# Value matmuls right behind the scores, in two attention layers of a four-part block

**Profiler page.** The page is one execution under the profiler, slowest core; times in us unless marked ns, Lnnn a source line. Parts: engine busy times, 40 slices in busy tenths (PEclk is TensorE's granted clock), DMA queues, the critical chain, the costliest instruction groups (busy, mean ns, idle before and its releaser), DMA issues. The chain is left out here.

```text
span 2394.5 us, 28960 instructions
## 1 busy us (share of the span) xinstructions
PE 2016.6 (84%) x8967; PEld 1457.7 (61%) x8967; DVE 1402.8 (59%) x2709; ACT 1113.3 (46%) x2101; POOL 834.3 (35%) x686
## 2 busy tenths in 40 slices
PE   3799978998899988997479999479899898995797
PEld 2566656666566655665257777357666576663576
DVE  4666656767666656763465555355566557543465
ACT  2376655666566655665232222126445354462322
POOL 1265534555355534554000000025444345342000
PEclk7799999998999999999699999579999999998899
DMA  2001001110101001011210000200000000000100
GB/s 86 18 15 41 26 20 45 37 37 19 38 32 37 28 23 45 28 32 40 82 47 0 1 0 1 108 1 1 19 19 15 6 18 19 14 15 28 53 18 18
DMA packets 36185, 67.58 MB, mean 28 GB/s; under 512 B 12496, under 2 KB 14672, under 8 KB 35664
## 3 DMA queue, kind: packets, MB, share of 16 engines
q1 hardware_dynamic: 36048, 65.90, 8.5%
HBM read 62.99 MB, written 2.88 MB: 28 GB/s over the span
## 5 line engine op out<-in xcount | busy, mean ns | idle before, releaser
L1115 POOL TENSOR_TENSOR a_probs_l<-a_probs,a_probs_h 128x512 fp32r<-128x512 f32 x480 | 631.3, 1317 | 867.1 <-PE a_pv L1492 595.1
L1175 ACT ACTIVATE a_probs_h<-a_score 128x512 fp32r<-128x512 f32 x480 | 287.3, 599 | 345.1 <-PE a_score L1479 338.9
L1314 DVE TENSOR_REDUCE a_mcol<-a_top 128x1 f32<-128x512 f32 (+3 forms) x528 | 319.3, 637 | 135.8 <-PE a_top L1452 125.7
L1450 PE MATMUL a_top<-a_keyh,a_qa 128*128 128x128 f32 (+3 forms) x768 | 267.3, 418 | 50.9 <-DVE a_mcol L1314 40.6
L1177 ACT ACTIVATE a_probs<-a_score 128x512 f32<-128x512 f32 x480 | 285.1, 594 | 19.7 <-POOL a_probs_l L1115 19.4
L1492 PE MATMUL a_pv<-a_probs_h,a_Vh 128*128 128x512 f32 x480 | 227.7, 474 | 3.8 <-POOL a_probs_l L1115 3.8
L1186 ACT ACTIVATE a_drow<-a_pv 1x512 f32<-1x512 f32 x192 | 113.1, 589 | 220.8 <-PE a_pv L1492 218.6
L1479 PE MATMUL a_score<-a_qa,a_keyh 128*128 128x512 f32 x480 | 196.1, 409 | 11.9 <-ACT a_probs L1177 9.2
L1450 PEld LDWEIGHTS a_top<-a_keyh,a_qa 128*128 128x128 f32 x768 | 158.1, 209 | 75.3 <-DVE a_mcol L1314 50.6
L1492 PE MATMUL a_pv<-a_probs_h,a_Vl 128*128 128x512 f32 x480 | 193.3, 403 | 0.0
L1492 PE MATMUL a_pv<-a_probs_l,a_Vh 128*128 128x512 f32 x480 | 192.8, 402 | 0.0
(11 more groups left out here) (211 smaller groups left out, 4164.6 us busy)
## 6 DMA issues: line engine op xcount, KB each, us to landing
a_rtile<-a_recips SPq DMA_DIRECT2D x176, 128.0 KB, 2.9
a_wo<-in_a_out SPq DMA_DIRECT2D x17, 512.0 KB, 3.2
f_stage<-in_f_weights SPq DMA_DIRECT2D x22, 384.0 KB, 3.3
a_wq_raw<-in_a_query SPq DMA_DIRECT2D x16, 512.0 KB, 3.2
a_rowsums<-a_drow SPq DMA_DIRECT2D x192, 2.0 KB
a_rot<-a_recips SPq DMA_DIRECT2D x16, 128.0 KB, 2.9
a_w_factor<-in_a_nope SPq DMA_DIRECT2D x1, 2048.0 KB, 8.0
a_w_factor<-in_a_wo SPq DMA_DIRECT2D x1, 2048.0 KB, 14.2
```

The lines of the kernel that those rows point to most:

```text
L1115: nc.gpsimd.tensor_tensor(probs_l[:, i % 2, :], probs[:, i % WHOLE, :], probs_h[:, i % 3, :].bitcast(F32), ALU.subtract).then_inc(lows_rea ...
L1175: nc.scalar.activation(probs_h[:, i % 3, :], score[i % 2][:], ACT.Exp, scale=scale)
L1314: nc.vector.tensor_reduce(mcol[:, q, heads[0]:heads[-1] + 1], v, AX.X, ALU.max).then_inc(top_free, 1)
L1450: nc.tensor.matmul(topb[i % 2][:, c * n:(c + 1) * n], qa[:, p % 2, h, q * P:(q + 1) * P], kh, start=True, stop=False)
```

**Starting point.**

- time, median of 3 runs: 2397.7 us (2396.72 to 2398.12)
- span of the profiled execution: 2394.5 us
- PE busy: 2016.6 us, 84%
- DVE busy: 1402.8 us, 59%
- ACT busy: 1113.3 us, 46%
- POOL busy: 834.3 us, 35%

**Reference program.**

```python
x = x + _layernorm(_L0_attn_ref(_layernorm(x), ...))
x = x + _layernorm(_L0_ffn_ref(_layernorm(x), ...))
x = x + _layernorm(_L1_attn_ref(_layernorm(x), ...))
x = x + _layernorm(_L1_ffn_ref(_layernorm(x), ...))

# within each attention
scores = jnp.einsum('bhqd,bhkd->bhqk', q, kf) / jnp.sqrt(jnp.asarray(HD, dt))
scores = jnp.where(causal, scores, jnp.finfo(dt).min)
attn = jax.nn.softmax(scores, axis=-1)
out = jnp.einsum('bhqk,bhkd->bhqd', attn, v)
```

**Modification.**

`finish(u - 2)`, which adds the value matmuls of unit u - 2 and, where they complete a group, its `evac`, moves from behind the step's share of other work to ahead of it. Since all engines walk the same list, TensorE's matmuls and ScalarE's evacuation copies both move; the order on VectorE and GpSimd stays. The steps of `late()`, at the change of sequence, and the end of the last sequence are untouched.

```diff
         for p in range(npair):
             for share in beside(p, has_prev, has_next):
                 add("unit", *units[u], ring="unit")
-                run(share)
                 if u >= 2:
                     finish(u - 2)
+                run(share)
                 u += 1
```

**Predicted.** TensorE was taken to bound the kernel where the change acts. Gains of 4 us and 3 us, less 2 us at sequence changes, gave about 5 us: 2392 us, 8 in 10 between 2379 and 2404.

**Outcome.** The kernel now needs 0.57% more time.

The changed kernel takes 2410.36 us (median of 4 runs, 2407.66 to 2416.65) against 2397.91 us for the kernel before (also of 4 runs, one more than in the table above): a ratio of 1.0057, with a 95% interval of 1.0042 to 1.0072. It is about 12.5 us slower.

What follows compares the result with a forecast made beforehand.

Steps and rivals of the forecast that it cites:

- an earlier start of GpSimd's low parts: Low parts (1317 ns) start once the second exponential is done, not at the step's end; the 595.1 us of waits aren't gain.
- Maxima and rotations: First layer, 400 to 1170 us: TensorE's waits for maxima (17.1 us) and rotations (3.3 us) shrink by a fifth, 4 us.
- The rest of both layers: Outside the first layer's 770 us stretch, both layers together were counted as 3 us more gain.
- The three sequence changes of each layer: Query transposes stand one value group nearer to the maxima that need them; 2 us lost over both layers.
- Exponentials no longer queue behind evacuation copies: On ScalarE, three copies delayed an exponential by 1.15 us; now they fall behind the unit's own exponentials.
- The rival: Value groups lose other work as cover, TensorE waits 0.1 us more for low parts per unit: 2410 us; slower given 0.19.

**Why the prediction was wrong.**

The forecast was 2392 us, some 5 us faster, with a range from 2379 to 2404 us; the kernel takes 2410.4 us, 12.5 us more than the kernel before. The main cause is that GpSimd's low-part subtractions ran beside VectorE's operations between SBUF tensors in the second layer's norms, on which TensorE waits. (A low part is the difference of the two exponentials of a unit, one 128x512 score tile; the unit's value matmuls need it. The change set the low parts free to start earlier.) With GpSimd made to wait for those two norms and all else as changed, the kernel took 2399.2 us, ratio 1.0002 to the kernel before; the same waits put into the kernel before changed nothing (ratio 1.0001).

- **The step that failed: an earlier start of GpSimd's low parts was given no cost.** The prediction held that GpSimd's 595.1 us of waiting for value matmuls is idle time of an engine with slack and no gain, which is right. It then let the low parts start once the second exponential is done, and asked whom that would serve, not what it would run into. The wait had kept GpSimd out of VectorE's way: in the kernel before, the four operations that normalize the next sequence's input ran from 1816.69 to 1819.03 us, and the low part held up by value matmuls began at 1820.59 us, when they were through. With the change each of three sequences lost 1.00 us of VectorE's time in the input's norm (four operations, 2.34 us before, 3.34 us after) and 1.05 us in the last product of the latent norm (0.43 us before, 1.47 us after).

- **The clock's part.** The forecast had no term for it. A step here is the time from one unit's scores to the next's. Four steps of the second layer hold the two norms and what follows them, in the head group that also prepares the next sequence. Over three sequences they grew by 10.0 us, from 53.8 to 63.8 us. TensorE's waits for VectorE at the two norms grew by 4.9 us of that: by 0.99 us for the input's norm and by 0.65 us for the maxima behind the latent norm, in each sequence. With GpSimd held off both norms the four steps took 51.3 us and the two waits were 6.1 us shorter in sum than in the changed kernel. In both comparisons the rest, 5.1 and 6.4 us, is mostly TensorE's matmuls at the lower clock. Worked out from the mean grant, these steps ran 10.2 us at half the clock (1.2 GHz) before, 23.9 us in the changed kernel and 6.8 us with the low parts held. The layer as a whole had 33.4, 51.1 and 43.6 us of it. Behind the input's norm the mean grant over 8 us was 0.79 after a wait of 2.38 us, where it was 1.00 after 1.39 us; but in the first sequence it stayed whole after a wait of 2.47 us, so the longer wait did not bring the lower clock each time.

- **Maxima and rotations would give about 4 us in the first layer.** Missed. Between 400 and 1170 us TensorE's waits for maxima went from 17.1 to 16.4 us and those for rotations from 3.3 to 1.1 us, 2.9 us in sum, while its waits for low parts rose from 2.0 to 5.9 us in the same stretch. The layer as a whole took 3.9 us longer, with 10.3 us more of it at half the clock.

- **The rest of both layers would give 3 us.** Its mechanism, rotations that come earlier on GpSimd, is seen in one step of the second layer: two of its waits fell from 2.5 to 1.5 us, and the step took 10.7 instead of 16.1 us over three sequences, with the low parts held as without. Other steps took this back, so the layer gained nothing from it in sum.

- **The three sequence changes of each layer would cost 2 us.** Too small. The steps that hold them took 51.3 us before and 55.9 us after in the first layer, 42.1 and 44.2 us in the second, 6.7 us more in sum. With the low parts held they took 55.1 and 47.7 us, so this is not the collision at the norms; its cause stays open.

- **Exponentials no longer queue behind evacuation copies.** Seen for the unit that was named (0.57 us after its scores instead of 1.15), without a gain in the end. With the evacuation copies put back behind the other work, and the value matmuls left in front, the kernel took 2406.6 us, ratio 1.0037, so this new order was, if anything, a small cost.

- **The rival: value matmuls lose their cover and the kernel takes 2410 us.** Its time was right by luck. Its reason was mostly wrong, and so was its sum: 0.1 us in each of 480 units is 48 us and would not give 2410. TensorE's waits for low parts rose by 6.1 us (3.8 to 9.9); and with the two norms protected they were 10.9 us in a kernel of 2399.2 us. Putting the maxima back in front in one step of each head group of the first layer gave 2407.2 us, ratio 1.0031, slower than the kernel before, but not clearly apart from the changed kernel.

What stays open: the protected kernel is level with the one before, so the earlier value matmuls bring nothing measurable as a whole. How the first layer's few microseconds divide between lost cover, ScalarE's order and the clock is not separated by these runs, and a layer's time is read from one execution of each kernel, while executions of the changed kernel differ by up to 9 us.

**What to carry to other kernels.**

In this kernel a wait of an engine with slack was useful: it decided what that engine's work ran beside. Before freeing such a wait, look up which operations of VectorE between SBUF tensors GpSimd's will now overlap and whether TensorE waits on them. Where it does, one explicit wait at that place keeps the new order elsewhere; and a lengthened wait is to be priced with the clock that falls behind it, not by its own length alone.

**What was not expected of the hardware.**

- VectorE's 128x256 product of two SBUF tensors took 0.43 us alone and 1.47 us when a GpSimd subtraction of 1.26 us ran beside it, nearly the sum; its 128x512 subtraction with one input in PSUM kept 0.69 us beside the same GpSimd work.
- With one more microsecond of waiting (2.38 instead of 1.39 us) the granted clock over the next 8 us was 0.79 instead of 1.00 in two of three sequences. The four steps that hold the two kinds of collision took 12.5 us less without them, where TensorE's waits there were only 6.1 us shorter.
